# Product keys: head sums in transposing matmuls, a reordered setup, a bf16 bias and key variances summed along rows

### Which function is being tuned?

```python
q = jnp.einsum('bnd,de->bne', x, w_q)                    # 2 * 8 heads * 128
mean = jnp.mean(q, axis=(0, 1)); var = jnp.var(q, axis=(0, 1))
q = (q - mean) * jax.lax.rsqrt(var + BN_EPS) * bn_gamma + bn_beta
q = q.reshape(b, n, 2, H, KD).transpose(2, 0, 1, 3, 4)
sim = jnp.einsum('pbnhd,hkpd->pbnhk', q, keys)           # 32 keys
sx, ix = jax.lax.top_k(sim[0], TOPK); sy, iy = jax.lax.top_k(sim[1], TOPK)
all_scores = (sx[..., :, None] + sy[..., None, :]).reshape(b, n, H, TOPK * TOPK)
scores, pk = jax.lax.top_k(all_scores, TOPK)             # 8 of 1024 experts
wd, wu = down_embed[indices], up_embed[indices]
h = gelu_new(jnp.einsum('bnd,bnhkd->bnhk', x, wd))
out = jnp.einsum('bnhk,bnhkd->bnd', jax.nn.softmax(scores, axis=-1) * h, wu)
```

### What was edited?

The head sums are matmuls with `is_transpose=True`, and the seven additions of pairs on DVE are gone, so that 64 head sums run where 57 did. In the setup, the product for the variances has the weights as the stationary operand and the covariance as the moving one, and DVE sums its product with `wqT` along rows, where TensorE summed with a column of ones. Down projections 4 to 7 stand between the steps of the setup, and 8 to 15 after it. The bias row is computed first, split into three bf16 parts on three partitions, and added by a bf16 matmul with three rows of ones. Hunks that only renumber waits are left out.

```diff
@@ -445,11 +445,11 @@
     POOL_STEPS = (None, None, 0, None, None, 1)
 
     RING, SIMS = 6, NT - 2
-    PAIRS = (39, 43, 53, 55, 57, 59, 61)
 
     DOWNS = 8 * NG
-    DOWN_BANKS = (6, 7, 0, 1, 0) + (5, 6, 7, 4) * 2 + (5, 6, 7)
-    FIRST, LAST, TOTAL = 5, 3, 10
+    DOWN_BANKS = (6, 7, 0, 1) + (4, 5, 6, 7) * 3
+    FIRST, LAST, TOTAL = 8, 3, 10
+    PARTS = 3
 
     def __init__(self, net):
         self.net = net
@@ -475,6 +475,8 @@
         self.ks = a.take(PC, PKEYS)
         self.m = a.take(512)
         self.brow = a.take(512)
+        self.brow_sum = a.take(256).bitcast(BF16)
+        self.ones_parts = a.take(P // 2).bitcast(BF16)
         self.top = a.take(PC, PTOP)
         self.idx = a.take(PC * PTOP).bitcast(U32)
         self.idxb = a.take(PC * PTOP // 2).bitcast(BF16)
@@ -486,6 +488,7 @@
         self.d8, self.e8 = a.take(PH, PTOP), a.take(PH, PTOP)
         self.z8, self.rz8 = a.take(PH), a.take(PH)
         self.dd, self.ed = a.take(PC, PKEYS), a.take(2, PC * PKEYS)
+        self.brow_parts = [self.brow_sum] + [self.ed[:, 0, 256 * i:256 * i + 256].bitcast(BF16) for i in range(2)]
         self.fx = a.take(2, PH * PKEYS)
         self.spread32 = a.take(PC * PTOP * PKEYS // 2)
         self.onehot = self.spread32.bitcast(BF16).rearrange("p (c v j) -> p c v j", c=PC, v=PKEYS)
@@ -499,6 +502,11 @@
     def pe(self, pe):
 
         net, bank, x = self.net, self.net.bank, self.net.x
+        for c in range(PC):
+            mm = pe.matmul(bank[3][0:self.PARTS, c * PKEYS:(c + 1) * PKEYS],
+                           self.beta[:, c:c + 1].broadcast_to([P, self.PARTS]), self.keysT[:, c, :],
+                           start=True, stop=True)
+        mm.then_inc(net["p_folded"], 1)
         for t in range(self.EARLY):
             if t == 0:
                 pe.wait_ge(net["p_centred"], 1)
@@ -513,46 +521,34 @@
         mm.then_inc(net["p_folded"], 1)
         for t in range(self.EARLY, ALL_NT):
             pe.matmul(bank[5][:, 0:P], self.xc[:, t, :], self.xc[:, t, :], start=False, stop=False)
-        pe.wait_ge(net["p_rest_row"], 1)
+        pe.wait_ge(net["p_rest_row"], 2)
         pe.matmul(bank[5][:, 0:P], self.shift[0:1, 0, :], self.shift[0:1, 1, :], start=False, stop=True) \
           .then_inc(net["p_moments"], 1)
-        pe.matmul(bank[3][:, 0:1], self.centre[0:1, :], net.ones[0:1, 0:1], start=True, stop=False)
-        pe.matmul(bank[3][:, 0:1], self.shift[0:1, 2, :], net.ones[0:1, 0:1], start=False, stop=True) \
+        pe.matmul(bank[2][:, 0:1], self.centre[0:1, :], net.ones[0:1, 0:1], start=True, stop=False)
+        pe.matmul(bank[2][:, 0:1], self.shift[0:1, 2, :], net.ones[0:1, 0:1], start=False, stop=True) \
           .then_inc(net["p_moments"], 1)
-        z = self.z.rearrange("p a b -> p (a b)")
-        pe.wait_ge(net["p_moments_copied"], 1)
-        for i in range(4 + 1):
-            if i == 3:
-                pe.wait_ge(net["p_gelu"], 4)
-            if i < 4:
-                pe.matmul(bank[4 + i], self.cov, self.wq[:, i * GW:(i + 1) * GW], start=True, stop=True) \
-                  .then_inc(net["p_cw"], 1)
-            if i:
-                j = i - 1
-                if j < 2:
-                    pe.wait_ge(net["p_gelu"], 3 + j)
-                pe.wait_ge(net["p_z"], j + 1)
-                if j >= 2:
-                    pe.wait_ge(net["p_varsum"], j - 1)
-                for k in range(4):
-                    c = 4 * j + k
-                    mm = pe.matmul(bank[j % 2][:, k:k + 1], z[:, c * P:(c + 1) * P], net.ones[:, 0:1],
-                                   start=True, stop=True)
-                mm.then_inc(net["p_var"], 1)
-        for c in range(PC):
-            if c == 0:
-                pe.wait_ge(net["p_moments_copied"], 2)
-            mm = pe.matmul(bank[3][0:1, c * PKEYS:(c + 1) * PKEYS], self.beta[:, c:c + 1], self.keysT[:, c, :],
-                           start=True, stop=True)
+        pe.wait_ge(net["p_moments_copied"], 2)
+        pe.wait_ge(net["p_gelu"], 2)
+        for i in range(4):
+            for k in range(4):
+                c = 4 * i + k
+                mm = pe.matmul(bank[4 + i][:, k * P:(k + 1) * P], self.wq[:, c * P:(c + 1) * P], self.cov,
+                               start=True, stop=True)
+            mm.then_inc(net["p_cw"], 1)
+        pe.wait_ge(net["p_z"], 1)
+        pe.wait_ge(net["p_moments_copied"], 3)
+        self.down_pe(pe, 4)
+        for part in range(4):
+            pe.wait_ge(net["p_keys_scaled"], part + 1)
+            for c in range(4 * part, 4 * part + 4):
+                mm = pe.matmul(bank[2][:, c * PKEYS:(c + 1) * PKEYS], self.wqT[:, c, :], self.ks[:, c, :],
+                               start=True, stop=True)
+            if part < 2:
+                pe.wait_ge(net["p_z"], part + 2)
+                self.down_pe(pe, 5 + part)
         mm.then_inc(net["p_folded"], 1)
-        for c in range(PC):
-            if c % 4 == 0:
-                pe.wait_ge(net["p_keys_scaled"], c // 4 + 1)
-            mm = pe.matmul(bank[2][:, c * PKEYS:(c + 1) * PKEYS], self.wqT[:, c, :], self.ks[:, c, :],
-                           start=True, stop=True)
-        mm.then_inc(net["p_folded"], 1)
-        pe.wait_ge(net["p_varsum"], 4)
-        self.down_pe(pe, 4)
+        pe.wait_ge(net["p_z"], 4)
+        self.down_pe(pe, 7)
         pe.wait_ge(net["p_m_copied"], 2)
         pe.wait_ge(net["p_cast"], 1)
         self.sim_pe(pe, 0)
@@ -572,8 +568,7 @@
                     self.rank_pe(pe, i + 2)
                 if i + self.LAST < NT:
                     self.sim_pe(pe, i + self.LAST)
-                if i + 1 not in self.PAIRS:
-                    self.sum_pe(pe, t, h)
+                self.sum_pe(pe, t, h)
                 if self.OUT <= i < self.OUT + 8:
                     self.out_pe(pe, 0, i - self.OUT, 1)
                 if h == self.TURN and t + 1 < NT:
@@ -628,15 +623,14 @@
 
         net = self.net
         i = t * PH + h
-        pe.wait_ge(net["p_weights"], self.weights(i, True))
-        paired = i in self.PAIRS
-        if h == paired and t:
+        pe.wait_ge(net["p_weights"], i + 1)
+        if h == 0 and t:
             pe.wait_ge(net["p_sums_copied"], t)
         for c in range(8):
             mm = pe.matmul(net.pairs[3][:, c * P:(c + 1) * P], self.wgt[:, i % self.RING, c * P:(c + 1) * P],
-                           net.ident, start=(h == paired and c % 4 == 0), stop=(h == PH - 1 and c % 4 == 3),
-                           skip_group_check=True)
-        mm.then_inc(net["p_summed"], 1 + paired)
+                           net.ident, start=(h == 0 and c % 4 == 0), stop=(h == PH - 1 and c % 4 == 3),
+                           is_transpose=True, skip_group_check=True)
+        mm.then_inc(net["p_summed"], 1)
 
     def down_pe(self, pe, i):
 
@@ -644,7 +638,7 @@
         c, g = divmod(i, NG)
         if i == 0:
             pe.wait_ge(net["xT_done"], NG)
-        if i >= self.FIRST + 4:
+        if i >= self.FIRST:
             pe.wait_ge(net["p_gelu"], i - 3)
         pe.matmul(net.bank[self.DOWN_BANKS[i]], self.down[:, c * P:(c + 1) * P], net.xT[1][:, g * GW:(g + 1) * GW],
                   start=True, stop=True).then_inc(net["p_h"], 1)
...
@@ -693,7 +679,8 @@
             pe.wait_ge(net["p_sim_copied"], t - 1 if t < self.LAST else t)
         bank = net.bank[self.sim_bank(t)]
         pe.matmul(bank, self.xcT[:, t * P:(t + 1) * P], self.m, start=True, stop=False)
-        pe.matmul(bank, net.ones[0:1, :], self.brow[0:1, :], start=False, stop=True).then_inc(net["p_sim"], 1)
+        pe.matmul(bank, self.ones_parts[0:self.PARTS, :], self.brow_parts[0][0:self.PARTS, :], start=False,
+                  stop=True).then_inc(net["p_sim"], 1)
 
     def rank_pe(self, pe, i):
 
...
@@ -715,20 +702,33 @@
         for j in range(PTOP):
             ins = act.activation(self.rank_ident[:, j, :], net.ident, ACT.Copy, scale=float(PTOP - j))
         ins.then_inc(net["p_rank_ident"], 1)
+        first, second = self.brow_parts[1], self.brow_parts[2]
+        rows = slice(0, self.PARTS)
         for i in range(4):
+            if i == 2:
+                act.activation(self.ones_parts[rows, :], net.ones[rows, :], ACT.Copy)
+                act.wait_ge(net["p_folded"], 1)
+                act.activation(first[rows, :], net.bank[3][rows, :], ACT.Copy).then_inc(net["p_rest_row"], 1)
             self.gelu_act(act, i)
         act.wait_ge(net["p_centred"], 2)
         act.activation(self.centre[0:1, :], net.bank[4][0:1, 0:P], ACT.Copy)
-        act.wait_ge(net["p_folded"], 1)
+        act.wait_ge(net["p_folded"], 2)
         for i, scale in enumerate((1.0, -1.0 / ALL_TOK, 1.0 / ALL_TOK)):
             ins = act.activation(self.shift[0:1, i, :], net.bank[6][0:1, 0:P], ACT.Copy, scale=scale)
         ins.then_inc(net["p_rest_row"], 1)
+        act.wait_ge(net["p_moments_copied"], 1)
+        act.activation(second[rows, :], self.brow[rows, :], ACT.Copy).then_inc(net["p_rest_row"], 1)
+        act.wait_ge(net["p_rstd"], 1)
```

(64 more changed lines are left out.)

### What does the profiler show before the change?

How to read it: one execution, slowest core, us unless ns; L and a number is a source line. 1 busy time by engine, 2 the same in 40 slices (tenths; PEclk the granted TensorE clock), 3 DMA queues, 4 the chain that set the end, 5 groups by cost and what they waited for, 6 DMA issues and landing times.

```text
span 1000.4 us, 12051 instructions; the slowest of 8 cores (986.3 to 1000.4 us)
## 1 busy us (share of the span) xinstructions
PE 870.0 (87%) x4346; PEld 473.3 (47%) x4346; DVE 607.9 (61%) x1734; ACT 298.3 (30%) x460; POOL 351.6 (35%) x236
## 2 busy tenths in 40 slices
PE   6889889898978798989999999377898999999963
PEld 3455448787767543444443433143343344443431
DVE  1774597999989666563433333688568624532367
ACT  2431510000000011011443334642563563422323
POOL 0012466999888566272520000000000003434212
PEclk9997989999998999999999999779899999999876
DMA  8004200000000050000300000526040000000200
GB/s 263 12 1 117 69 0 2 1 2 2 1 1 2 1 180 1 1 0 1 110 0 1 0 1 10 98 44 82 6 143 3 1 1 1 0 1 0 85 0 6
DMA packets 15887, 31.19 MB, mean 31 GB/s; under 512 B 4323, under 2 KB 12756, under 8 KB 14420
## 3 DMA queue, kind: packets, MB, share of 16 engines
q1 hardware_dynamic: 15828, 30.42, 11.2%
HBM read 28.52 MB, written 1.70 MB: 30 GB/s over the span
## 4 chain that ended last, share of the span: by engine, by line
PE 60%; DVE 20%; POOL 10%; issue 5%; ACT 3%; DMA 2%; SPq 0%; POOLq 0%; DVEq 0%; ACTq 0%
PE banks L1419 7%; PE banks L1431 6%; DVE late_weights L2005 5%; POOL work L966 4%; PE banks L2158 4%; DVE work L866 3%; PE banks L2159 3%; PE banks L1817 3%; PE banks L1793 3%; PE banks L2202 3%; PE banks L636 3%; PE banks L621 2%; PE banks L1771 2%; PE banks L1302 2%; PE banks L1072 1%
## 5 line engine op out<-in xcount | busy, mean ns | idle before, releaser
L236 POOL TENSOR_TENSOR rstd<-variance_eps,constants 128x4 f32<-128x4 f32 (+1 forms) x17 | 16.9, 994 | 392.8 <-DVE variance_eps L220 392.8
L966 POOL TENSOR_TENSOR work<-work 128x1024 f32<-128x1024 f32 x64 | 140.9, 2226 | 7.9 <-DVE work L928 4.2
L636 PEld LDWEIGHTS banks<-constants,work 128*128 128x128 f32 x912 | 117.4, 204 | 23.8 <-issue 9.5
L636 PE MATMUL banks<-constants,work 128*128 128x128 f32 x912 | 120.0, 289 | 8.5 <-DVE work L870 5.9
L2005 DVE TENSOR_REDUCE late_weights<-banks 128x1 f32<-128x512 f32 (+3 forms) x192 | 95.3, 552 | 35.1 <-PE banks L1773 28.8
L1875 ACT ACTIVATE work<-banks 128x1024 f32<-128x1024 f32 (+3 forms) x96 | 74.4, 812 | 78.3 <-PE banks L1795 60.0
L1503 DVE TENSOR_TENSOR work<-work,banks 128x512 f32<-128x512 f32 x60 | 41.2, 688 | 83.0 <-ACT work L1477 83.0
L866 DVE SCALAR_TENSOR_TENSOR work<-banks,work 128x1024 f32<-128x1024 f32 x64 | 77.4, 1216 | 20.3 <-PE banks L708 16.6
L1771 PE MATMUL banks<-work 96*128 96x512 bf16 (+3 forms) x192 | 62.3, 364 | 14.7 <-DVE work L1961 12.8
L1419 PE MATMUL banks<-xT,expert_weights 128*128 128x512 f32 x136 | 74.8, 635 | 0.0
L1477 ACT ACTIVATE work<-banks,expert_weights 128x512 f32<-128x512 f32 x68 | 46.6, 687 | 85.5 <-PE banks L1419 85.4
(11 more groups left out here) (320 smaller groups left out, 1571.0 us busy)
## 6 DMA issues: line engine op xcount, KB each, us to landing
expert_weights<-in_e_w SPq DMA_DIRECT2D x2, 2176.0 KB
late_weights<-in_t_tw SPq DMA_DIRECT2D x1, 2048.0 KB, 7.7
work<-split_q SPq DMA_DIRECT2D x32, 64.0 KB
expert_weights<-in_t_tw SPq DMA_DIRECT2D x1, 2048.0 KB, 8.8
work<-split_k SPq DMA_DIRECT2D x8, 192.0 KB
expert_weights<-in_e_wg SPq DMA_DIRECT2D x1, 1152.0 KB, 7.0
expert_weights<-in_e_wu SPq DMA_DIRECT2D x1, 1152.0 KB, 10.6
expert_weights<-in_e_wd SPq DMA_DIRECT2D x1, 1152.0 KB, 12.5
```

Of the source, the lines that this page charges most:

```text
L636: mm = pe.matmul(net.pairs[3][:, c * P:(c + 1) * P], self.wgt[:, i % self.RING, c * P:(c + 1) * P], net.ident, start=(h == paired and c % ...
L966: pool.tensor_tensor(out=e, in0=bc(fx[:, h, :], 2, PKEYS), in1=bc(ed[:, PH + h, :], 1, PKEYS), op=ALU.mult).then_inc(net["p_pairs"], 1)
```

### How long did it take before?

| what | value |
|---|---|
| time, median of 3 runs | 1005.06 us (1002.75 to 1006.97) |
| the profiled execution: its time | 1002.21 us |
| the profiled execution: span of its slowest core | 1000.4 us (cores 986.3 to 1000.4) |
| mean granted TensorE clock, the two dies | 0.934 and 0.933 of full speed |
| PE busy | 870.0 us (87%) |
| DVE busy | 607.9 us (61%) |
| POOL busy | 351.6 us (35%) |
| ACT busy | 298.3 us (30%) |

### Faster or slower?

Run time went down by 2.5%.

| | before | after |
|---|---|---|
| median time | 1002.75 us (5 runs, 1002.05 to 1006.97) | 975.23 us (5 runs, 974.74 to 988.18) |
| ratio, 95% interval | | 0.9753 [0.9721, 0.9785] |
| first turn, from the start of the centring matmuls | 52.6 us | 43.3 us |
| mask 8 (second tile) | 98.2 us | 87.9 us |
| mask 32 (fifth tile) | 175.9 us | 165.0 us |

The kernel is 27.5 us faster by the medians, 24.8 us by the ratio (0.0247 x 1002.75). The five lower rows are starts of instructions in the two traces, each counted from the first centring matmul of its core, as the median of the eight cores. (A mask is the instruction with which DVE masks the weights of one head step; eight masks make a tile.) Of 24.5 us gained by the last head sum, 9.3 stand at the first turn, 1.6 more come up to the start of the fifth tile, 7.4 in the fifth and sixth tiles, and 6.2 in the last two.

A forecast was written before the change was run, and what follows sets the result against it. The prediction took TensorE to bound the setup, DVE and GpSimd the loop's middle, and GpSimd its end. Gains of 7 + 3 + 4 + 9 = 23 us, less 5 us for the clock, gave 987 us, range 974 to 1001.

The forecast's parts named there:

- The rate of the head sums: Loop: one head sum, 16 passes in 1.78 us, becomes eight transposing passes in 0.88 us.
- the 45 us forecast: Loop: TensorE's work falls by 57 x 1.78 - 64 x 0.88 = 45 us.
- little of this lies on the path in the middle: Middle of the loop: DVE busy 51.45 of 52 us and GpSimd 48.13, so little of TensorE's 45 us counts.
- The 3 us that I counted there: Middle of the loop: 3 us gained from TensorE's smaller work, with the shorter bias matmuls of later tiles.
- The additions in the full middle, 4 us: Full middle of the loop: two of the seven additions of pairs, 2.13 us each, leave DVE, worth 4 us.
- The end, 9 us: End of the loop: five additions gone and halved sums give 6 us of the 25 us there, 3 us before.
- GpSimd did become the limit: Near the loop's end: GpSimd, 17.33 of 25 us busy, becomes the limit once DVE and TensorE have less work.
- The setup, 7 us: Setup before the first turn: about 7 us earlier, with down projections filling gaps of the variance chain.
- all my four terms: Setup: one-column sums dropped 3.5 us, short bias 4.5, beta rows 1, less 2 charged for DVE's row sums.
- The 5 us taken off for the clock: Whole forecast: 5 us deducted, since a less busy TensorE may lose more of its granted clock, already 0.93 in the last stretch.
- the way that I named to a slower kernel: Loop: transposing passes don't hold the clock, it falls to 1.2 GHz, ending near 1012 us; slower had chance 0.07.

### Why was the prediction right, and where its terms were not?

The forecast was 987 us with a range of 974 to 1001; measured were 975.23 us, near the low end. Two things made the gain of 24.8 us (by the ratio; 27.5 by the medians). The larger is a pair of changes in the loop that had to come together: transposing head sums alone gave a ratio of 0.9986 [0.9968, 1.0003], dropping the seven additions alone 0.9993 [0.9971, 1.0014], both on the old setup 987.63 us, 0.9853 [0.9817, 0.9890], which is 14.7 us. The other is the setup, with 10 to 12 us of the total: the first turn, with which the loop starts, comes 9.3 us earlier, about 8 of them because TensorE's granted clock no longer falls to 1.2 GHz.

- The rate of the head sums, read from eight transposing passes of the next layer at 0.88 us, was right: TensorE's time in head sums falls from 120.0 to 75.0 us, the 45 us forecast, and in a middle tile its busy time falls from 23.35 to 16.69 us.
- That little of this lies on the path in the middle was right: a middle tile took 25.70 us before and after, because DVE is busy 25.42 us of it. The 3 us that I counted there all the same were too many: from the second to the fourth tile 0.6 us came. What the first tile gave is less sure, 1.0 us by the medians of all cores and 3.9 by those of cores 4 to 7, since before the change it took 43.6 to 47.6 us, depending on the core.
- The additions in the full middle, 4 us: the fifth and sixth tiles gave 7.4. The step that fell short is the price of an addition as its 2.13 us alone, with nothing there for the shorter head sums. On core 4 the two tiles took 60.7 us before, 57.6 without the additions alone, 57.4 with transposing head sums alone and 53.2 with both, so about half of the 7.4 us belongs to the head sums.
- The end, 9 us (6 in the last tile, 3 before): 6.2 us came in the last two tiles. On core 4 the last gave 6.7 us, and the one before it took 1.5 us longer (26.30 for 24.80). That the halved head sums were needed there was right: without the additions but with the old head sums TensorE is busy 20.62 of 21.50 us in the last tile, and with the additions and the new head sums DVE is busy 17.00 of 19.10. GpSimd did become the limit, as forecast: the chain ends in 5.74 us of its weights.
- The setup, 7 us, came out at 9.3, but that the two are near is luck, for its terms were wrong. I counted 3.5 us for dropping the one-column sums on TensorE, 4.5 for the short bias and 1 for the earlier beta rows, and charged 2 us for DVE's row sums. What was left out is the clock. Before the change it was halved on the way to the first turn, for 6.8 us on core 2, which turned at 47.7 us from the centring, up to 23.9 us on core 6, which turned at 55.8; the other six cores lie on the line between, 0.47 us for each microsecond at 1.2 GHz. By that line the old setup would have turned at 44.5 us without any (an estimate); the new one, which keeps 0.98 to 1.00 on six cores, turns there at 43.3. So some 8 us are the clock, and all my four terms together are little more than 1 us: going back to the f32 bias cost 0.8 us, and with down projections late and the bias in f32, which leaves only row sums and early beta rows of the new setup, the first turn stood at 52.5 us, against 52.6 before. The bias had been priced at the halved clock, 1.5 us three times, although the third on that chain took 1.05 us already before. The spread down projections, which I treated as mere filling, are what keeps the clock: moving four of them back cost 4.4 us with the bf16 bias (10.2 to 13.7 us at 1.2 GHz) and 8.4 us with the f32 bias (52.5 - 44.1; 17.1 to 20.5 us at 1.2 GHz). Their gelus move with them and hold the turn too; how much of the 4.4 us is theirs is not shown.
- The 5 us taken off for the clock had the wrong sign. In the loop the clock did fall, to 0.80 in one middle tile, but there TensorE had 7 us to spare and the tile stayed at 25.70 us; and in the setup the clock rose, on core 4 from 0.50 to 1.00 between 90 and 94 us. Without the 5 us the terms add up to 23, against 24.5 found at the last head sum; that too is luck, since they missed by 2.3 and 3.4 us one way and by 1.4 and 2.8 the other. A fall of the clock was also the way that I named to a slower kernel. The Trainium skill, "TensorE: Matmul & The Clock Gate", Part 4 (PE-mode transpose), says that transposing passes do not count as activity for the clock gate in the way that others do. The lower clock of the loop after (0.80 to 0.93 from the second to the fifth tile, where before it was 1.00 in three of the four and 0.93 in one) agrees with that, and 1.00 in the sixth and the last tile, with the same head sums in them, does not show it; TensorE was also idle for longer in the middle tiles, so no run here tells the two apart.

### What carries over to other kernels?

Where two engines are both nearly full in a stretch, take work off both and test the pair, and read it tile by tile: over the whole kernel each edit alone measured as nothing here, since the last tiles gave part of its gain back and the rest is within the interval, and whoever had tried them one at a time would have dropped both. When a stretch hands its chain from TensorE to another engine, put independent wide matmuls into the gap: here the last of them cost the chain 0.94 us, and the clock was full when it came back. When the same stretch takes 47.7 us on one core and 55.8 on another, compare their granted clocks before pricing single instructions. A fall of the clock counts only where the engine has no slack; read the busy time of the window before charging for it.

### What did the runs show of the hardware?

TensorE's granted clock fell while the profile shows it busy without a gap. Before the change it was busy 4.00 of 4.00 us from 82 to 86 us, in 59 matmuls mostly of one or 32 columns, and the clock fell to 0.71 in the next 4 us and to 0.50 from 90 to 98 us, where f32 matmuls of 512 columns filled it fully; only then did it rise (PE busy, clock, DMA share, GB/s of core 4):

```profile
...
82.00:86.00 4.00, 4.00 (x59) 1.00 0.01 4
86.00:90.00 4.00, 4.00 (x24) 0.71 0.07 9
90.00:94.00 4.00, 4.00 (x5) 0.50 0.94 327
94.00:98.00 4.00, 4.00 (x5) 0.50 1.10 258
98.00:102.00 4.00, 4.00 (x6) 0.59 0.90 296
...
```

In the kernel after, with down projections of 512 columns between, it stayed at 1.00 from 78 to 102 us on the same core. How long the clock stayed low differed from core to core of one execution, 6.8 to 23.9 us in the same setup.

A transposing pass of f32 takes as long as a plain one, about 0.11 us (0.88 / 8 and 1.78 / 16); what halves is their number. The Trainium skill, "TensorE: Matmul & The Clock Gate", names the transpose mode four times faster for f32 in its section Terms. The trace does not agree for whole head sums, loads of the stationary operand included: there it is twice, 0.88 us for 1.78.
